# Feed-forward batch by batch, with the image attention of batches 1 to 3 placed inside feed-forward units

### Which function is being tuned?

```python
def _layernorm(x, axis=-1, eps=1e-05):
    m = jnp.mean(x, axis=axis, keepdims=True)
    v = jnp.var(x, axis=axis, keepdims=True)
    return (x - m) / jnp.sqrt(v + eps)
...
    def _L1_xattn_ref(p, k_v, W_k, b_k, ln_gamma, ln_beta):
...
        kv = k_v @ W_k.T + b_k
        out = jnp.einsum('bij,bjd->bid', p, kv)
        scale = IMAGE_DIMS ** (-0.5)
        sim = jnp.einsum('bid,bjd->bij', out, kv) * scale
        mu = jnp.mean(sim, axis=-1, keepdims=True)
        var = jnp.var(sim, axis=-1, keepdims=True)
        sim = (sim - mu) * jax.lax.rsqrt(var + EPS) * ln_gamma + ln_beta
        attn = jax.nn.softmax(sim, axis=-1)
        return attn

    def _L1_ffn_ref(x, w_gate, w_up, w_down):
...
        h = jax.nn.silu(jnp.einsum('bsh,hi->bsi', x, w_gate)) * jnp.einsum('bsh,hi->bsi', x, w_up)
        h_sparse = _sparsify_2to4(h)
        return jnp.einsum('bsi,ih->bsh', h_sparse, w_down)
    x = x + _L0_xattn_ref(ctx_512, _layernorm(x, axis=-1), L0_xattn_W0, ...)
    x = x + _L0_ffn_ref(_layernorm(x, axis=-1), L0_ffn_gate_w, ...)
    x = x + _L1_xattn_ref(_layernorm(x, axis=-1), ctx_512, L1_xattn_W_k, ...)
    x = x + _L1_ffn_ref(_layernorm(x, axis=-1), L1_ffn_w_gate, L1_ffn_w_up, L1_ffn_w_down)
    return x
```

### What was edited?

The 16 units now run batch by batch; the quarters are rotated so that the last quarter of a batch is the first of the next, which makes 13 loads and splits of weights (4 before). The attention stage prepares the keys of all four batches, but runs the attention of batch 0 alone, and the norm and transposes of its feed-forward input. The attention of batches 1 to 3 is cut into six half-batches of two tiles (class `Later`). Each is spread by `later_plan` over slots of two units: slots 0 to 3 lie before the four gate and up tiles of a unit, slots 4 and 5 before the two pairs of down tiles. The context product of a half has 256 columns. To free two of the eight PSUM banks for the attention, gate and up products rotate over three banks (four before), and the down accumulators over three (four before). The result is stored per batch as it is done, the last batch tile by tile; the sparsification of the last unit hands over its down operands by halves.

```diff
+UNITS = Q * B
+ORDER = [(b, (q - b) % Q) for b in range(B) for q in range(Q)]
+SPLIT = [sum(ORDER[k][1] != ORDER[k - 1][1] for k in range(1, n + 1)) for n in range(UNITS)]
+FIRST = [SPLIT.index(s) for s in range(SPLIT[-1] + 1)]
...
+    def gate_bank(self, n, r):
+        return self.GU[2 * (RQ * n + r) % 3]
+
+    def up_bank(self, n, r):
+        return self.GU[(2 * (RQ * n + r) + 1) % 3]
...
+    def acc(self, n, i):
+        return self.ACC[(TB * n + i) % 3]
...
+    def act_down(self, act, s, r):
+        act.wait_ge(self.ld_dn[r % self.SLOTS], self.loads(s, r))
+        if FIRST[s] == UNITS - 1:
+            act.wait_ge(self.products, RQ * FIRST[s] + r + 1)
+        elif s >= 1:
+            act.wait_ge(self.acc_done, TB * FIRST[s])
+        act.copy(self.w_hi[r][:, self.down_at(FIRST[s]), :], self.raw_dn[:, r % self.SLOTS, :]).then_inc(self.down_hi, 1)
...
+    def pe_gate_up(self, pe, n, r):
+        c = ORDER[n][0] % 2
+        x_hi, x_lo = self.x_hi[c], self.x_lo[c]
+        pe.wait_ge(self.gate_up_lo, RQ * SPLIT[n] + r + 1)
+        for j, bank in ((0, self.gate_bank(n, r)), (1, self.up_bank(n, r))):
+            m = 2 * (RQ * n + r) + j - 3
+            if m >= 0:
+                pe.wait_ge((self.silu, self.hid_made)[m % 2], m // 2 + 1)
+            for d in range(DC):
+                w = slice(P * d, P * d + P)
+                ins = product3(pe, bank, self.w_hi[r][:, j, w], self.w_lo[r][:, j, w], x_hi[:, d, :], x_lo[:, d, :],
+                               d == 0, d == DC - 1)
+            ins.then_inc((self.gates, self.products)[j], 1)
...
-                u.pe_gate_up(pe, 0, 0, tiles=(0,), first=True)
+                for i in range(TB):
...
+                    norm.pe_turn(pe, i)
+                pe.wait_ge(norm.lo_done, TB)
+                for j in range(TB):
+                    s = slice(N + CTX * j, N + CTX * j + CTX)
+                    ins = product3(pe, OB, first_hi[:, s], first_lo[:, s], x_hi[:, j, :], x_lo[:, j, :], j == 0, j == TB - 1)
+                ins.then_inc(o_done, 1)
...
+    def fetch(self, pool, h, k):
+        for i in range(2):
+            if k == 1:
+                pool.wait_ge(self.added, 4 * h + i + 1)
+            elif h >= 1:
+                pool.wait_ge(self.turned[0], 2 * h)
+            j = 2 * (TB + 2 * h + i) + k
+            pool.indirect_dma_start(out=self.xn[:, i, :], out_offset=None, in_=self.rt["y_dram"],
+                                    in_offset=bass.IndirectOffsetOnAxis(ap=self.rt["slot"][:, j:j + 1], axis=0)
...
+    def pe_turn(self, pe, k, h):
+        for i in range(2):
+            m = 2 * h + i
+            pe.wait_ge(self.xn_ready[k], m + 1)
+            if k == 1:
+                pe.wait_ge(self.sim_free, m + 1)
+            elif h >= 1:
+                pe.wait_ge(self.lo_done[1], 2 * h - 1 + i)
+            for d in range(DC):
+                ins = pe.transpose(self.AT[i][:, P * d:P * d + P], self.normed(k, i)[:, P * d:P * d + P], self.ident[:, :])
+            ins.then_inc(self.turned[k], 1)
+
+    def pe_context(self, pe, h):
+        (x_hi, x_lo), _ = self.halves(h)
+        pe.wait_ge(self.lo_done[0], 2 * h + 2)
+        for j in range(TB):
+            s = slice(N + CTX * j, N + CTX * j + CTX)
+            ins = product3(pe, self.AT[0][:, 0:self.HN], self.keys["hi"][:, h // 2, s], self.keys["lo"][:, h // 2, s],
+                           x_hi[:, j, :], x_lo[:, j, :], j == 0, j == TB - 1)
+        ins.then_inc(self.o_done, 1)
+
+    def pe_similar(self, pe, h):
+        pe.wait_ge(self.o_lo_done, h + 1)
+        for i in range(2):
+            s = slice(P * i, P * i + P)
+            product3(pe, self.AT[i], self.o_hi[:, s], self.o_lo[:, s], self.keys["hi"][:, h // 2, 0:N],
+                     self.keys["lo"][:, h // 2, 0:N], True, True).then_inc(self.sim_done, 1)
+
...
+    def dve_centre(self, dve, h):
+        for i in range(2):
+            m = 2 * h + i
+            dve.wait_ge(self.sim_done, m + 1)
...
+            dve.scalar_tensor_tensor(out=self.y[:, i, :], in0=self.AT[i], scalar=self.smv[:, m, 0:1],
+                                     in1=self.keys["gamma"][:, :], op0=ALU.subtract, op1=ALU.mult
+                                     ).then_inc(self.sim_free, 1)
+
+    def dve_scores(self, dve, h):
+        for i in range(2):
+            m = 2 * h + i
+            dve.wait_ge(self.rs_ready, m + 1)
+            dve.wait_ge(self.sim_free, m + 1)
+            self.link(dve.scalar_tensor_tensor(out=self.y[:, i, :], in0=self.y[:, i, :], scalar=self.rs[:, m:m + 1],
+                                               in1=self.keys["beta"][:, :], op0=ALU.mult, op1=ALU.add))
+            dve.tensor_reduce(self.nmax[:, m:m + 1], self.y[:, i, :], AX.X, ALU.max, negate=True).then_inc(self.y_ready, 1)
+
+    def dve_prob(self, dve, h):
+        for i in range(2):
+            m = 2 * h + i
+            dve.wait_ge(self.prob_ready, m + 1)
+            self.link(dve.reciprocal(self.rden[:, m:m + 1], self.den[:, m:m + 1]))
+            dve.scalar_tensor_tensor(out=self.X[:, TB + m, :], in0=self.y[:, i, :], scalar=self.rden[:, m:m + 1],
+                                     in1=self.X[:, TB + m, :], op0=ALU.mult, op1=ALU.add).then_inc(self.x_added, 1)
+
...
+def later_plan():
+
+
+    plan = {}
+    for h in range(Later.HALVES):
+        a, c = 12 * h, 12 * h + 6
+        steps = {"fetch0": a - 5, "add0": a - 4, "add1": a, "norm0": a + 1, "turn0": a + 3, "context": a + 4,
+                 "similar": a + 5, "centre": c, "scores": c + 1, "exp": c + 2, "prob": c + 2, "norm1": c + 3,
+                 "turn1": c + 5}
+        if h == 0:
+            steps.update(fetch0=None, add0=None, add1=1, norm0=2, context=6, similar=7, centre=7, scores=7)
+        for name, slot in steps.items():
+            plan.setdefault((name, slot), []).append(h)
+    return plan
...
+        def starts(n):
+            return n < UNITS and FIRST[SPLIT[n]] == n
...
+                def slot_work(slot):
+                    for h in due("turn0", slot):
+                        later.pe_turn(pe, 0, h)
+                    for h in due("context", slot):
+                        later.pe_context(pe, h)
+                    for h in due("similar", slot):
+                        later.pe_similar(pe, h)
+                    for h in due("turn1", slot):
+                        later.pe_turn(pe, 1, h)
+
+                for r in range(1, RQ):
+                    slot_work(r)
+                    u.pe_gate_up(pe, 0, r)
+                for n in range(1, UNITS):
+                    for r in range(RQ):
+                        slot_work(6 * n + r)
+                        if r == 0 and n % Q == 0:
+                            pe.wait_ge(later.lo_done[1], TB * (n // Q))
+                        u.pe_gate_up(pe, n, r)
+                    slot_work(6 * n + 4)
+                    pe.wait_ge(u.hid_lo_done, RQ * n)
+                    u.pe_down(pe, n - 1, (0, 1))
+                    slot_work(6 * n + 5)
+                    u.pe_down(pe, n - 1, (2, 3))
+                for k in range(2):
+                    pe.wait_ge(u.hid_lo_done, RQ * LAST + k + 1)
+                    u.pe_down(pe, LAST, (2 * k, 2 * k + 1))
...
+                def hidden(n, r):
+                    if n >= 1:
+                        dve.wait_ge(u.hid_lo_done, RQ * (n - 1) + r + 1)
+                    u.dve_hid(dve, n, r, sg, hid[:, r, :])
...
+                def split(n, r):
+                    dve.wait_ge(u.hid_hi_done, RQ * n + r + 1)
+                    dve.tensor_tensor(hid_lo[:, r, :], hid[:, r, :], hid_hi[:, r, :].bitcast(F32),
                                       ALU.subtract).then_inc(u.hid_lo_done, 1)
...
+                hidden(0, 0)
+                for r in range(1, RQ):
+                    pre(r)
+                    hidden(0, r)
+                    post(r)
+                keep_two(0, 0)
+                keep_two(0, 1)
+                for n in range(1, UNITS):
+                    pre(6 * n)
+                    split(n - 1, 0)
+                    hidden(n, 0)
+                    for r in range(1, RQ):
+                        split(n - 1, r)
+                    post(6 * n)
+                    for r in range(1, RQ):
+                        pre(6 * n + r)
+                        hidden(n, r)
+                        post(6 * n + r)
+                    evac(n - 1, 0)
+                    pre(6 * n + 4)
+                    keep_two(n, 0)
+                    pre(6 * n + 5)
+                    evac(n - 1, 1, 2)
+                    if n == LAST:
+                        split_half(n, 0)
+                    keep_two(n, 1)
+                    if n == LAST:
+                        split_half(n, 1)
+                    evac(n - 1, 3)
+                evac(LAST, 0, 1, 2, 3)
```

More of the change, by code:

```diff
@@ L8 @@
 from contextlib import ExitStack
-from itertools import islice
 import concourse.bass as bass
@@ L1404, in pool_down @@
                            ALU.subtract).then_inc(self.down_lo, 1)
```

(221 more changed lines are left out.)

707 lines of the change are left out of this document (363 added, 344 removed).

### Where does the old version spend its time?

The page is one execution under the profiler, slowest core; times in us unless marked ns, Lnnn a source line. Parts: engine busy times, 40 slices in busy tenths (PEclk is TensorE's granted clock), DMA queues, the critical chain, the costliest instruction groups (busy, mean ns, idle before and its releaser), DMA issues. The chain is left out here.

```text
span 1154.0 us, 15603 instructions
## 1 busy us (share of the span) xinstructions
PE 976.8 (85%) x4579; PEld 811.2 (70%) x4580; DVE 649.3 (56%) x1383; ACT 375.2 (33%) x640; POOL 264.2 (23%) x296
## 2 busy tenths in 40 slices
PE   4997459999999974333568799999999999999996
PEld 3873259999999962222456688888888888888884
DVE  7986744423443226867887445656445455664444
ACT  5875144323333323234334112222222212222120
POOL 0564033320424104467133002010030101110000
PEclk8998679999999995666679899999999999999998
DMA  8357055422634214412012001110020100000001
GB/s 315 76 139 224 10 199 172 165 99 72 204 122 145 79 40 121 149 41 69 1 37 73 1 1 37 37 35 1 0 73 0 36 0 18 18 1 1 37 37 73
DMA packets 35421, 85.33 MB, mean 74 GB/s; under 512 B 5936, under 2 KB 6064, under 8 KB 34096
## 3 DMA queue, kind: packets, MB, share of 16 engines
q1 hardware_dynamic: 26800, 61.72, 15.4%
q0 software_dynamic: 8576, 23.08, 7.6%
HBM read 61.97 MB, written 22.81 MB: 73 GB/s over the span
## 5 line engine op out<-in xcount | busy, mean ns | idle before, releaser
L72 PE MATMUL ps<-f_x_lo,f_w_hi 128*128 128x512 f32 x512 | 203.0, 396 | 13.5 <-POOL f_w_lo L1398 6.8
L73 PE MATMUL ps<-f_x_hi,f_w_lo 128*128 128x512 f32 x512 | 201.9, 394 | 0.0
L74 PE MATMUL ps<-f_x_hi,f_w_hi 128*128 128x512 f32 x512 | 201.6, 394 | 0.0
L1460 DVE TENSOR_TENSOR f_hid<-moe_rows,ps 128x512 f32<-128x512 f32 x64 | 43.7, 684 | 198.6 <-ACT moe_rows L1455 198.4
L72 PEld LDWEIGHTS ps<-f_x_lo,f_w_hi 128*128 128x128 f32 x512 | 97.7, 191 | 35.3 <-DVE f_hid L1460 7.2
L1455 ACT ACTIVATE moe_rows<-ps 128x512 f32<-128x512 f32 x64 | 38.3, 600 | 229.3 <-PE ps L74 229.1
L74 PEld LDWEIGHTS ps<-f_x_hi,f_w_hi 128*128 128x128 f32 x512 | 97.7, 191 | 20.8
L73 PEld LDWEIGHTS ps<-f_x_hi,f_w_lo 128*128 128x128 f32 x512 | 97.8, 191 | 20.4
L72 PE MATMUL ps<-gu_w_lo,m_xT_hi 128*128 (+1 forms) x312 | 106.1, 340 | 4.0 <-DVE m_xT_lo L1704 3.8
L72 PE MATMUL ps<-f_w_lo,kv_c_hi 128*128 128x512 f32 x256 | 102.3, 400 | 5.4 <-DVE x L2299 5.4
L73 PE MATMUL ps<-f_w_hi,kv_c_lo 128*128 128x512 f32 x256 | 102.2, 399 | 0.0
(11 more groups left out here) (300 smaller groups left out, 1951.3 us busy)
## 6 DMA issues: line engine op xcount, KB each, us to landing
raw<-in_moe_gu SPq DMA_DIRECT2D x32, 352.0 KB, 4.3
y_scratch<-m_y SPq DMA_DIRECT2D x39, 256.0 KB, 2.2
raw<-in_ffn_gu SPq DMA_DIRECT2D x16, 512.0 KB, 3.5
raw<-in_moe_dn SPq DMA_DIRECT2D x24, 256.0 KB
x<-in_x SPq DMA_DIRECT2D x4, 1024.0 KB, 12.0
gat_rows<-g_ybuf SPq DMA_DIRECT2D x16, 256.0 KB, 3.3
xn_scratch<-g_xn SPq DMA_DIRECT2D x16, 256.0 KB, 4.2
raw<-in_ffn_dn SPq DMA_DIRECT2D x16, 256.0 KB, 2.9
```

The costliest lines, as they stand in the source:

```text
L72: eng.matmul(out, lhs_hi, rhs_lo, start=start, stop=False)
L73: eng.matmul(out, lhs_lo, rhs_hi, start=False, stop=False)
L74: return eng.matmul(out, lhs_hi, rhs_hi, start=False, stop=stop)
L1460: dve.tensor_tensor(out, sg[:, k, :], self.UP[k], ALU.mult).then_inc(self.hid_made, 1)
```

### What were the times without the change?

| | before |
|---|---|
| median of 3 runs | 1157.11 us (1154.88 to 1157.75) |
| profiled execution, its own time | 1155.69 us |
| its span | 1154.0 us |
| TensorE matmul busy | 976.8 us (85%) |
| VectorE busy | 649.3 us (56%) |
| ScalarE busy | 375.2 us (33%) |
| GpSimd busy | 264.2 us (23%) |
| chain of waits, share of the span | PE 44%, DVE 4% |

### What was expected?

TensorE was taken to bound the kernel from 660 us on. Start 498 us, units 527, attention 40, first units 8, stalls 18 and tail 8 gave 1,099 us of span, 1,102 us by the median; range 1,070 to 1,138 us.

### Did it help?

New time over old: 0.9586, so faster.

The median fell from 1156.9 to 1108.6 us (1107.1 to 1110.3); the ratio is 0.9586, with a 95% interval from 0.9565 to 0.9606. The span of the profiled execution is 1107.9 us.

What follows compares the result with a forecast made beforehand.

Steps and rivals of the forecast that it cites:

- The start of the units: End of the attention stage, now only batch 0's attention plus norm and turns: feed-forward units begin at 498 us.
- TensorE's work for the attention: Six half-batches inside the units: 96 transposes, 15 us, and 108 products at 0.229 us at most, 25 us; together 40 us.
- The first two units: Start of the feed-forward units: fresh weights and a pipeline to fill lose some 8 us.
- The stalls of the later units: Twelve units carrying moved attention: in-order engines, three banks, sometimes doubled VectorE instructions; 1.5 us per unit, 18 us.
- its way to slower: In each of 12 units VectorE, GpSimd (13 weight splits, gathers) and TensorE wait over 6 us: 1,165 us; slower 0.07.
- VectorE's load: In the units: 18 us per unit plus 8 us of moved work, so 26 us in a unit of 36, which fits.
- The tail: End of the kernel: 10 us of idle TensorE and the stores come to 8 us.

### Why was the prediction near, and which of its terms were mis-sized?

**The main cause.** The kernel became 48 us faster because the image attention of batches 1 to 3 costs less under the feed-forward units than in a stage of its own. With the attention of these batches left out (and the sums of their expert rows), the kernel before became 85.0 us faster and the changed kernel only 47.9 us, which is 37.1 us of the gain. This is net of what the new order of the units costs: with GpSimd's repeated subtractions of the weight splits cut short, the changed kernel became another 24.4 us faster. The other 10.9 us remain without any attention of these batches. The traces of the two kernels without it divide them, by spans that are 13.0 us apart: the units begin 3.3 us earlier, TensorE does not wait 5.6 us in them for the feed-forward norms of batches 1 to 3, and it is idle 3.5 us less at the end. These three are read from the traces and were not tested one by one.

**The start of the units.** The forecast put it at 498 us; it is at 500.6 us, where it was at 583.9 us before. That step held.

**TensorE's work for the attention.** The forecast gave 40 us, with each product of 256 columns priced like one of 512. The trace shows 0.12 us for 256 columns and 0.87 us for eight transposes (0.156 us each were assumed, 1.25 us for eight), so one half-batch takes 2 x 0.87 + 12 x 0.12 + 6 x 0.23 = 4.6 us, and six take 27 us. The term was 13 us too large.

**The first two units.** The forecast gave 8 us to fill the pipeline. With GpSimd's subtractions of the weight splits cut to 8 columns, TensorE had no idle time from 560 to 1050 us and 5.7 us after that, and the units took 1082.2 - 500.1 = 582.1 us. With 527 us of products and 27 us for the attention, 22 us are left. Some 16 us of them lie before 560 us: the 183 products of 512 columns, 12 of 256 and 8 transposes that start in these 60 us are 44 us of work at full clock, TensorE is idle for 10 us, and the granted clock is 0.84 from 490 to 560 us. The longest wait in the changed kernel, 8.6 us (6.4 us with the subtractions cut), is one of them: the scores of the first half-batch come in the second unit, while VectorE is still at the sparsification of the first. The term was some 8 us too small. The other 6 us had no term: 4 us of spacing slightly above the assumed 0.229 us in the later units, and 2 us at the end, where the granted clock is 0.95.

**The stalls of the later units.** The forecast allowed 1.5 us in each of 12 units, 18 us, for engines that work in order, for three banks in place of four, and for VectorE instructions that take twice as long at times, of which it gave no cause. In the row that it had (1.47 us in place of 0.74) GpSimd was adding expert rows. In the units the cause is GpSimd's splitting of the weights, which the new order does 13 times in place of 4. With all loads and roundings kept and only the subtractions cut from 512 columns to 8, the kernel took 1084.2 us, so the subtractions cost 24.4 us. From 560 to 1050 us TensorE was then busy for 490 of 490 us, with the same banks and the same order of instructions: there these cost nothing by themselves. So two of the three reasons that the forecast gave for its 18 us account for no idle time there; the third, the slow VectorE instructions, was right but tied to no cause, and the splits stood only in its way to slower (over 6 us in each of 12 units; with the splits' 25.7 us of span it came to 2.1 us per unit, and as idle time in three places, not in every unit). VectorE's load was forecast well: 26 of 36 us is 72%, and with the subtractions cut short it is busy for 71% from 560 to 1000 us. In the changed kernel the 24.4 us show as 13 us of idle time from 560 to 1080 us, as some 3 us more idle time before 560 us, and as products that run at a lower mean clock (0.78 in place of 0.84 from 490 to 560 us, 0.99 in place of 1.00 after that).

**How the splits come to cost that.** Neither the splits nor the attention do it alone. Without the attention, with all 13 splits, TensorE was busy for 439.87 of 440 us from 560 to 1000 us, and VectorE for 64%. With both, VectorE is busy for 80% of that stretch (the time that its instructions stand is in this), and what is held up comes late on TensorE: comparisons for the sparsification that take 1.9 us took 6.4 us beside two splits at 724 us, and the chain of waits leads from there to the transposes at 753 us, for which TensorE waited 3.3 us. The waits around 600 and 900 us have the same chain. Another way is that GpSimd's own small steps of the attention queue behind its splits. The traces show little of it: ahead of all three waits GpSimd had been idle for 3.2 us when the norm's step came to it, and only in the chain that leads to 600 us did a step of it stand behind a split (2.4 us, at 560 us). That the subtractions cost 24.4 us is shown by the run without them; how these divide between the two ways is read from the traces and was not tested.

**The tail.** The forecast took 10 us of idle time and stores to 8 us. TensorE's idle time in the last 27.9 us fell from 10.4 to 6.2 us, so the step was right in direction and 2 us too small. With the old tail put back (the last sparsified operand handed over as a whole, the last batch stored in one piece) the changed kernel took 1116.2 us, 7.6 us more, and TensorE was idle for 13.0 us there: the old tail costs more in the new order than it did in the old one.

**The sum.** 1,102 us was forecast and 1108.6 us measured, inside the range. In spans, 1,099 us became 1107.9 us: 2.6 us more by the start, 13 us less by the attention's work, some 8 us more by the first units, some 8 us more by the stalls (18 us against 25.7 us between the spans with and without the subtractions), 2 us less by the tail, and 6 us more that had no term (rounded, so they add up to within a microsecond). Errors of 15 us one way took away more than half of some 25 us the other way, so the middle was near in part by luck.

### What carries over to other kernels?

A stage that leaves the main engine half idle gets cheaper when its steps are moved under work that keeps that engine busy (here from 85.0 to 47.9 us), if the engines that do the moved steps have room: price the steps on the main engine at their true widths, and add up the busy time of the engine that prepares them, with the slowdown that it will meet there. A new order of loops that makes another engine repeat its preparation is not free because that engine is idle: look for instructions whose mean grows when the two engines overlap, and cut the repeated work to a few columns to price it. Giving the low parts of the weights to ScalarE, which is busy for 41% of the units here, was not tried.

### What did the runs show of the hardware?

In this case VectorE instructions that read two operands from SBUF do not run beside GpSimd's two-input subtraction: three comparisons of 1.89 us, the first of which came 0.08 us behind two subtractions in a row, took 6.44 us (5.50 us for the first), the time of both subtractions and their own. Instructions with one operand in PSUM and one in SBUF kept their time: 29 of the 64 products of gate and up in the changed kernel ran beside a subtraction, and their mean is 0.69 us, as for the others. So did a reduction with a single SBUF operand, 0.69 us at 790.33 us beside subtractions. GpSimd waits as well: its subtractions of 512 columns took 1.27 us each around 752 us, and 1.65 and 1.74 us around 745 us, between VectorE instructions with two SBUF operands. Those of 1024 columns kept a mean of 2.40 us.

The Trainium skill, "SBUF — State Buffer", section "SBUF: two separate sides", says that VectorE, with two SBUF inputs (against a GpSimd instruction that reads SBUF) or in a mode that uses both its ports, and GpSimd contend for one pair of ports, and that the first to start holds it for the whole instruction. The trace agrees that the loser waits in full (6.44 us beside two splits, 1.89 us alone). Here VectorE waited for two GpSimd instructions in a row, not one.
